# An LSTM feeding a spiking layer on one core: chunks of 4 steps, stationary weights for g and o, seeds multiplied in other steps

**Profiler page.** One profiled execution on the slowest core, in us unless ns is written; L12 is line 12 of the kernel. 1 busy time (PEld: TensorE's weight loads), 2 busy tenths in 40 slices (PEclk: granted clock), 3 DMA queues, 4 the chain that ended last, 5 costly groups with the idle time before them and its releaser, 6 DMA issues.

```text
span 2118.3 us, 258504 instructions
## 1 busy us (share of the span) xinstructions
PE 1608.3 (76%) x113228; PEld 1430.8 (68%) x113228; DVE 1774.0 (84%) x10524; ACT 744.5 (35%) x5122; POOL 559.4 (26%) x2575
## 2 busy tenths in 40 slices
PE   6777777777777777777777777777777777777776
PEld 5666666666666666666666666666666666666665
DVE  5888888888888888888888888888888888888886
ACT  2333333333333333333333333333333333333332
POOL 2222222222222222222222222222222222222222
PEclk7999999999999999999999999999999999999998
DMA  2000000000000000000000000000000000000000
GB/s 74 3 3 3 3 3 3 4 3 3 3 3 3 3 3 3 3 3 4 3 3 3 3 3 3 3 3 3 3 4 3 3 3 3 3 3 3 3 3 4
DMA packets 56722, 10.25 MB, mean 5 GB/s; under 512 B 55712, under 2 KB 55840, under 8 KB 56448
## 3 DMA queue, kind: packets, MB, share of 16 engines
q1 hardware_dynamic: 56160, 9.46, 2.4%
q10 hardware_dynamic: 544, 0.53, 0.1%
HBM read 7.87 MB, written 2.10 MB: 5 GB/s over the span
## 4 chain that ended last, share of the span: by engine, by line
DVE 70%; ACT 15%; issue 12%; PE 2%; DVEq 1%; DMA 0%; ACTq 0%; POOLq 0%; POOL 0%
DVE ft_ps L259 13%; DVE ot L272 10%; DVE rec L242 10%; DVE ft_ps L266 9%; DVE u L248 8%; ACT scan_add L339 6%; DVE c_half L284 5%; ACT tf L336 5%; DVE unit_ps L259 4%; DVE h_pad L278 3%; DVE spikes L251 3%; ACT scan_mul L342 3%; DVE scan_add L262 2%; DVE wy L237 1%; ACT ft_ps L347 1%
## 5 line engine op out<-in xcount | busy, mean ns | idle before, releaser
L172 PE MATMUL f_ps<-wh_sb,h_pad 128*16 128x64 f32 x16384 | 430.2, 223 | 492.0 <-DVE h_pad L278 488.6
L172 PEld LDWEIGHTS f_ps<-wh_sb,h_pad 128*16 128x16 f32 x16384 | 251.0, 96 | 660.1 <-DVE h_pad L278 656.4
L336 ACT ACTIVATE tf<-ft_ps 128x4 f32<-128x4 f32 x1024 | 178.2, 174 | 1224.8 <-DVE ft_ps L259 1224.8
L351 POOL TENSOR_TENSOR decay<-u,a_unit 128x4 f32<-128x4 f32 x1024 | 205.5, 201 | 1254.6 <-DVE u L248 1239.6
L182 PE MATMUL g_ps<-h_pad,wh_sb 128*32 128x2 f32 x32768 | 465.8, 173 | 1.1 <-issue 1.1
L172 PE MATMUL o_ps<-wh_sb,h_pad 128*16 128x64 f32 x16384 | 457.8, 222 | 0.9 <-issue 0.9
L172 PE MATMUL rec_ps<-v_sb,spikes 128*2 128x64 f32 x16416 | 451.3, 220 | 6.4 <-DVE spikes L251 6.4
L182 PEld LDWEIGHTS g_ps<-h_pad,wh_sb 128*32 128x32 f32 x32768 | 431.8, 112 | 3.6 <-issue 3.6
L172 PE MATMUL i_ps<-wh_sb,h_pad 128*16 128x64 f32 x16384 | 420.5, 220 | 2.2 <-issue 2.2
L259 DVE STREAM_TRANSPOSE ft_ps<-f_ps 128x64 f32<-128x64 f32 x1024 | 271.8, 265 | 48.7 <-PE f_ps L172 48.0
L172 PEld LDWEIGHTS rec_ps<-v_sb,spikes 128*2 128x2 f32 x16416 | 299.6, 85 | 8.7 <-DVE spikes L251 8.7
(11 more groups left out here) (79 smaller groups left out, 1737.8 us busy)
## 6 DMA issues: line engine op xcount, KB each, us to landing
x_seed<-x SPq DMA_DIRECT2D x128, 16.0 KB, 1.6
x_res<-x SPq DMA_DIRECT2D x128, 16.0 KB, 1.6
out<-out_unit SPq DMA_DIRECT2D x128, 16.0 KB, 1.4
wx_sb<-wx SPq DMA_DIRECT2D x1, 1024.0 KB, 6.5
wh_sb<-wh SPq DMA_DIRECT2D x1, 1024.0 KB, 8.6
bias_sb<-bias ACTq DMA_DIRECT2D x1, 384.0 KB, 4.2
wt_sb<-wt SPq DMA_DIRECT2D x1, 256.0 KB, 8.7
v_sb<-v SPq DMA_DIRECT2D x1, 256.0 KB, 9.3
```

What stands on the lines that cost most here:

```text
L172: last = nc.tensor.matmul(ps[C * j:C * j + rows, 0:HB], left(k), w[:, k, lo:lo + HB], start=start and k == 0, stop=k == HALVES - 1, skip_g ...
L336: nc.scalar.activation(by_half(tf[:, :]), batch_rows(ft_ps), ACT.Tanh, scale=0.5).then_inc(forget_parts, 1)
L351: nc.gpsimd.tensor_tensor(decay[:, :], u[:, :], a_unit[:, :], ALU.mult).then_inc(decay_ready, 1)
```

**Old kernel.**

| what | value |
|---|---|
| measured, median of 3 runs | 2122.19 us |
| the profiled execution's own time | 2120.12 us |
| its span | 2118.3 us |
| granted TensorE clock, mean | 0.987 |
| TensorE matmul, busy | 1608.3 us (76%), 113228 instructions |
| VectorE, busy | 1774.0 us (84%), 10524 instructions |
| ScalarE, busy | 744.5 us (35%), 5122 instructions |
| GpSimd, busy | 559.4 us (26%), 2575 instructions |
| chain that ended last | DVE 70%, ACT 15%, issue 12%, PE 2% |

**Computes.**

```python
# LSTM, 1024 steps
a = x_t @ Wx + b + prev_h @ Wh
i, f, o = sigmoid(a[:, :H]), sigmoid(a[:, H:2*H]), sigmoid(a[:, 2*H:3*H])
g = tanh(a[:, 3*H:])
next_c = f * prev_c + i * g
next_h = o * tanh(next_c)
# y = x + h; spiking layer, 1024 steps
a = clip(alpha, ALPHA_LO, ALPHA_HI)
ut = a * (ut - st) + (1 - a) * (y_t @ W.T + st @ Vz)   # Vz: V with a zero diagonal
st = (ut - 1.0 > 0)
# out = y + s
```

**Change tried.**

- Chunks have 4 steps, not 8, and the spiking layer runs 5 steps behind.
- o, like g, has its weights stationary and comes out by units. The transpose of o on VectorE is gone, and ScalarE takes the tanh of 4 columns and not of 64.
- The seeds are no longer written into the gates' banks by TensorE. The products of x and Wx of the next chunk are spread over steps 0, 1 and 2, into two banks of their own (gi_ps for g and then i, yfo_ps for y times W, f and then o), always with x stationary. f and i are copied out of there by ScalarE, g and o are transposed out of there by VectorE; GpSimd adds the bias, and ScalarE copies the four into the gates' banks at the end of step 3.
- x is loaded once for a chunk, and doubled by GpSimd; the halving of Wh is gone, and ScalarE's scales are halved.
- ScalarE takes g ahead of i.
- The transpose of f goes to SBUF, that of y times W is moved into step 1 behind the scan, and GpSimd's decay is apart from its drive. TensorE multiplies zeros in the first chunk and once in each step 3.
- The loops of VectorE and ScalarE go over 12 and 8 chunks for each round, and the preparation of the weights of the spiking layer is moved to GpSimd but for one of its parts.

The core of the diff follows. Lines taken away are mostly left out, since the functions of before are shown above.

```diff
 HALVES = HB // C
 GATES = 4
-F, I, O, G = (g * HID for g in range(GATES))
-ORDER = [1, 0, 2, 3]
+F, I, G, O = (g * HID for g in range(GATES))
+ORDER = [1, 0, 3, 2]
 ZW = GATES * HID
-STEPS = 8
+STEPS = 4
 ROWS = BATCH * STEPS
 CHUNKS = TIME // STEPS
-LAST = TIME - STEPS
 LAG = STEPS + 1
-EARLY = 2
-G_COLS = 32
-WARM_UPS, WARM_COLS = 24, 512
+EARLY = 1
+WARM_UPS, WARM_SEEDS, WARM_COLS = 14, 4, 512
+DVE_CHUNKS, DVE_FIRST, ACT_CHUNKS = 12, 4, 8
 KB = HALVES * BATCH
 ALPHA_LO = float(np.exp(-1.0 / 5.0))
 ALPHA_HI = float(np.exp(-1.0 / 25.0))
 THRESHOLD = 1.0
-PARTS = 3
...
+        def product_unit(ps, right, w, gate, cols):
             for m in range(HALVES):
                 for k in range(HALVES):
+                    for j in range(GROUPS):
+                        lo = gate + 128 * m + C * j
+                        last = nc.tensor.matmul(ps[C * j:C * (j + 1), m, cols], w[:, k, lo:lo + C], right(k),
                                                 start=False, stop=k == HALVES - 1, skip_group_check=True)
             return last
...
+        def pe_x(ps, gate, halves=range(HALVES)):
+            for k in halves:
+                for j in range(GROUPS):
+                    cols = wx_sb[:, k, gate:gate + HID]
+                    if gate in (F, I):
+                        cols = cols[:, HB * j:HB * (j + 1)]
+                    else:
+                        cols = cols.rearrange("p (m n) -> p m n", m=HALVES)[:, :, C * j:C * (j + 1)]
+                    last = nc.tensor.matmul(ps[C * j:C * j + ROWS, 0:HB], x_seed[:, k, :], cols,
+                                            start=k == 0, stop=k == HALVES - 1, skip_group_check=True)
+            return last
+        def pe_zeros(n, cols=WARM_COLS):
+            for i in range(n):
+                nc.tensor.matmul(rec_ps[0:C, 0:cols], idle_bf[:, 0:C], idle_bf[:, 0:cols], start=True, stop=True,
+                                 skip_group_check=True)
+        def pe_y(pe, t0):
+            pe.wait_ge(y_ready, t0)
+            pe.wait_ge(wt_ready, HALVES)
+            pe.wait_ge(o_turned, t0)
+            product(yfo_ps, ROWS, lambda k: y_new[:, k, :], wt_sb, True).then_inc(wy_summed, STEPS)
+        def pe_next(pe, s, t0, first=False):
+            if s == 0:
+                pe.wait_ge(x_doubled, t0 + 2 * STEPS)
+                pe.wait_ge(i_taken, t0)
+                pe_x(gi_ps, G, (0,))
+            if s == 1:
+                pe_x(gi_ps, G, (1,)).then_inc(g_multiplied, STEPS)
+                if not first:
+                    pe.wait_ge(wy_ready, t0)
+                pe_x(yfo_ps, F).then_inc(f_multiplied, STEPS)
+            if s == 2:
+                pe.wait_ge(f_taken, t0 + STEPS)
+                pe_x(yfo_ps, O).then_inc(o_multiplied, STEPS)
+                pe.wait_ge(g_turned, t0 + STEPS)
+                pe_x(gi_ps, I).then_inc(i_multiplied, STEPS)
...
+        def pe_rec(pe, s, vv, zeros=0):
             pe.wait_ge(s_ready, vv + 1 + EARLY)
+            pe_zeros(zeros)
             product(rec_ps, BATCH, lambda k: spikes[:, k, (s - 2) % STEPS, :], v_sb, True).then_inc(rec_summed, 1)
+        def pe_lstm(pe, t0, s, first=False):
+            t, at = t0 + s, BATCH * s
+            new = s == 0 and not first
+            pe.wait_ge(h_ready, t + 1)
+            if new:
+                pe.wait_ge(f_set, t0)
+            product(f_ps, ROWS, lambda k: h_left(s, k, at), wh_sb, False, F).then_inc(f_summed, 1)
+            if new:
+                pe.wait_ge(i_set, t0)
+            product(i_ps, ROWS, lambda k: h_left(s, k, at), wh_sb, False, I).then_inc(i_summed, 1)
+            if new:
+                pe.wait_ge(g_set, t0)
+            product_unit(g_ps, lambda k: h_of(s)[:, k, :], wh_sb, G, slice(at, at + BATCH)).then_inc(g_summed, 1)
+            if new:
+                pe.wait_ge(o_set, t0)
+            product_unit(o_ps, lambda k: h_of(s)[:, k, :], wh_sb, O, slice(at, at + BATCH)).then_inc(o_summed, 1)
+        def turn(unit, ps):
+            return nc.vector.transpose(unit.rearrange("p k r -> p (k r)"), ps[:, 0:HALVES * C])
...
+        def dve_lstm(dve, s, t0, spiking):
+            t = t0 + s
+            gate_o = by_half(to[:, :])
+            dve.wait_ge(f_summed, t + 1)
+            nc.vector.transpose(ft[:, :], f_ps[:, 0:HB]).then_inc(ft_ready, 1)
+            dve.wait_ge(i_summed, t + 1)
+            nc.vector.transpose(it_ps, i_ps[:, 0:HB]).then_inc(it_ready, 1)
+            if spiking and s == 0:
+                dve.wait_ge(y_ready, t)
             dve.wait_ge(forget_parts, 2 * (t + 1))
             nc.vector.scalar_tensor_tensor(out=scan_add[:, :, 2], in0=tf[:, :], scalar=1.0, in1=c_half[:, :],
                                            op0=ALU.add, op1=ALU.mult).then_inc(scan_parts, 1)
             dve.wait_ge(scan_parts, 3 * (t + 1))
+            nc.vector.tensor_tensor_scan(scan_flat, scan_mul[:, :, :].rearrange("p m s -> p (m s)"),
                                          scan_add[:, :, :].rearrange("p m s -> p (m s)"),
                                          0.0, ALU.mult, ALU.add).then_inc(c_ready, 1)
+            if spiking and s == 1:
+                dve_wy(dve, t0)
+            if s == 2:
+                dve.wait_ge(g_multiplied, t0 + STEPS)
+                dve.wait_ge(g_set, t0)
+                turn(g_next[:, :, :], gi_ps).then_inc(g_turned, STEPS)
+            if s == 3:
+                dve.wait_ge(o_multiplied, t0 + STEPS)
+                dve.wait_ge(o_set, t0)
+                turn(o_next[:, :, :], yfo_ps).then_inc(o_turned, STEPS)
             dve.wait_ge(o_ready, t + 1)
+            dve.wait_ge(tanh_ready, t + 1)
             nc.vector.scalar_tensor_tensor(out=h_of((s + 1) % STEPS), in0=gate_o, scalar=1.0,
                                            in1=by_half(c_tanh), op0=ALU.add, op1=ALU.mult).then_inc(h_ready, 1)
...
         def act_chunk(act, t0):
             for s in range(STEPS):
                 t = t0 + s
+                lo, hi = BATCH * s, BATCH * (s + 1)
                 def batch_rows(unit):
+                    return unit.rearrange("p (m r) -> p m r", r=C)[:, :, lo:hi]
+                if s == 2:
+                    act.wait_ge(f_multiplied, t0 + STEPS)
+                    act.wait_ge(f_set, t0)
+                    nc.scalar.activation(f_next[:, :], yfo_ps[:, 0:HB], ACT.Copy).then_inc(f_taken, STEPS)
+                if s == 3:
+                    act.wait_ge(i_multiplied, t0 + STEPS)
+                    act.wait_ge(i_set, t0)
+                    nc.scalar.activation(i_next[:, :], gi_ps[:, 0:HB], ACT.Copy).then_inc(i_taken, STEPS)
                 act.wait_ge(ft_ready, t + 1)
+                nc.scalar.activation(by_half(tf[:, :]), batch_rows(ft[:, :]),
+                                     ACT.Tanh, scale=0.25).then_inc(forget_parts, 1)
+                act.wait_ge(g_summed, t + 1)
+                nc.scalar.activation(by_half(scan_mul[:, :, 2]), g_ps[:, :, lo:hi],
+                                     ACT.Tanh, scale=0.5).then_inc(scan_parts, 1)
                 act.wait_ge(it_ready, t + 1)
                 nc.scalar.activation(by_half(scan_add[:, :, 1]), batch_rows(it_ps),
+                                     ACT.Tanh, scale=0.25).then_inc(scan_parts, 1)
                 act.wait_ge(o_summed, t + 1)
+                nc.scalar.activation(by_half(to[:, :]), o_ps[:, :, lo:hi],
+                                     ACT.Tanh, scale=0.25).then_inc(o_ready, 1)
                 act.wait_ge(c_ready, t + 1)
+                nc.scalar.activation(c_tanh, scan[:, :, 2], ACT.Tanh, scale=0.5).then_inc(tanh_ready, 1)
+            act.wait_ge(f_next_ready, t0 + STEPS)
+            nc.scalar.activation(f_ps[:, 0:HB], f_next[:, :], ACT.Copy).then_inc(f_set, STEPS)
+            act.wait_ge(i_next_ready, t0 + STEPS)
+            nc.scalar.activation(i_ps[:, 0:HB], i_next[:, :], ACT.Copy).then_inc(i_set, STEPS)
+            act.wait_ge(g_next_ready, t0 + STEPS)
+            nc.scalar.activation(g_ps, g_next[:, :, 0:ROWS], ACT.Copy).then_inc(g_set, STEPS)
+            act.wait_ge(o_next_ready, t0 + STEPS)
+            act.wait_ge(o_ready, t0 + STEPS)
+            nc.scalar.activation(o_ps, o_next[:, :, 0:ROWS], ACT.Copy).then_inc(o_set, STEPS)
...
         def pool_x(pool, t0):
+            nc.gpsimd.tensor_copy(x_keep[:, :, :], x_seed[:, :, :]).then_inc(x_kept, STEPS)
+            pool.wait_ge(x_in, 4 * t0 + 32)
+            pool.wait_ge(x_kept, t0 + STEPS)
+            nc.gpsimd.tensor_scalar(x_seed[:, :, :], x_load[:, :, :], 2.0, None,
                                     ALU.mult).then_inc(x_doubled, STEPS)
+        def pool_rows_bias(pool, rows, n, taken, ready, t0):
+            pool.wait_ge(taken, t0 + STEPS)
+            nc.gpsimd.tensor_tensor(rows[:, :], rows[:, :], bias_fi[:, n, :], ALU.add).then_inc(ready, STEPS)
+        def pool_unit_bias(pool, unit, n, turned, ready, t0):
+            pool.wait_ge(turned, t0 + STEPS)
+            nc.gpsimd.tensor_tensor(unit[:, :, 0:ROWS], unit[:, :, 0:ROWS],
```

(183 more changed lines are left out.)

227 lines of the change are left out of this document (77 added, 150 removed).

**Effect.** New time over old: 0.9959, so close to no change.

The kernel after took 2114.92 us, the median of 6 runs (2113.18 to 2116.54), beside 2123.02 us for the kernel before (2122.09 to 2126.87). The ratio is 0.9959, with a 95% interval of 0.9946 to 0.9971: 8 us, 0.4%, faster. The profiled execution took 2116.54 us, its span is 2114.7 us and the mean granted clock 0.991 (0.987 before).

What follows compares the result with a forecast made beforehand. The prediction took the dependent loop from h to h as the bound: 256 chunks of 7.8 us plus 30 us for start and end made 2027 us, shaded to 2018 us for overlapping intrusions, range 1955 to 2075.

Steps and rivals of the forecast that it cites:

- The loop from h to h bounds the kernel.: Whole kernel: a loop of dependent work, not one engine, sets the time; a plain step took 1.95 us before.
- With g ahead of i, the scan no longer waits for a second tanh behind i: ScalarE, each step: the scan is spared a second tanh, which came 0.07 us later in the kernel before.
- the 0.09 us taken off each step: Each step: reordering g and i and dropping o's transpose shorten it from 1.95 to 1.86 us.
- Without the transpose of o, h follows the tanh of c: VectorE, each step: h starts about 0.03 us after the tanh of c ends, not 0.07 us.
- A chunk of 4 at 7.8 us.: Each new chunk: four steps of 1.86 us plus 0.09, 0.07 and 0.2 us of added costs make 7.8 us.
- the 0.36 us charged: Added in each chunk: 0.09 us for three VectorE turns, 0.07 for the second h, 0.2 for two seed products.
- Two seed products: TensorE, each chunk: two seed products wait for a turn after the scan and delay the next f, 0.1 us each.
- Start and end at 30 us.: Outside the chunks: about 48 us before falls to 30, without halving of weights and with 5 trailing spike steps, not 9.
- The way to the slower side: Relay from TensorE into the banks comes late, stalling each chunk another 0.5 us: about 2150 us; slower given 0.09.
- its own sum of 2027: Whole kernel: 256 chunks of 7.8 us plus 30 us; shaded to 2018 us because some intrusions may overlap.

**Why the prediction was wrong.**

The forecast was 2018 us with a range of 1955 to 2075, faster; the kernel took 2114.92 us, faster by 8 us where 104 were forecast. The direction was right, the size was not. The main cause is the order of two waits on VectorE. The operation that makes h waits first for the tanh of o, done 0.2 us earlier, and then for the tanh of c, which is always last. With these two lines exchanged and nothing else the kernel took 2052.39 us, 62 us less; with both counted on one semaphore it took 2052.85 us; with one wait and a second put ahead of it, fulfilled about a microsecond before, 2113.04 us. The late wait, written last behind another, costs about 0.07 us in each step (h 0.10 us after the tanh of c, and 0.03 with the waits exchanged), and that lies on the loop from h to h. By the medians of the four steps of a chunk, the exchange gave 0.10, 0.07, 0.07 and 0.00 us: in the first step a collision on VectorE went too (last section), and in the last step a product on TensorE took the gain up (fifth point).

- **The loop from h to h bounds the kernel.** This held: taking these 0.07 us away moved the time by 62 us. The profile of the kernel before also held the warning: in the one step of a chunk with a second wait ahead of h, h started 0.11 us after its inputs were done, in the plain steps 0.03 us after the transpose of o.
- **"With g ahead of i, the scan no longer waits for a second tanh behind i": most of the 0.09 us taken off each step.** This step failed. It took g's sum for ready early, and it isn't: the last pass of g ends 1.12 us after h, and the tanh of g starts 1.21 us after h, just when i's transpose is done too. Either order then puts the second tanh at 1.28 and the scan at 1.48 us. With i ahead of g again on ScalarE the kernel took 2104.64 us, 10 us less and not some 61 us more (0.06 us in 1024 steps). With half of g's product left out the scan came 0.03 us earlier in the two middle steps of a chunk and 0.06 us in the last, and the kernel took 2064.66 us: there it is g's sum on TensorE that holds the scan. About 16 of those 50 us lie in the first step, where g's sum holds nothing.
- **"Without the transpose of o, h follows the tanh of c", by about 0.03 us instead of 0.07.** The mechanism was right, and the gap is 0.03 us as soon as the waits are in the better order: from the scan to h 0.42 to 0.43 us against 0.46 before. As the change was written the gap was 0.10 us, so that term turned from a gain into a loss of 0.03 us a step. The forecast priced the waits at nothing; this is the step that cost most.
- **A chunk of 4 at 7.8 us.** It was 8.00 us: 51 us over 256 chunks. With the waits exchanged it is 7.76 us, but not by the forecast's terms, so that its nearness is luck: the plain steps take 1.90 us and not 1.86, and what comes on top in a chunk is 0.17 us and not the 0.36 us charged.
- **Two seed products (x times Wx for the next chunk) that intrude on the next step's product for f by 0.1 us each.** One does: once the waits are exchanged, the seed product for i holds f of a chunk's last step by 0.11 us (0.32 us after h and not 0.21). The seed product for f, in the second step, holds nothing that shows (the next f comes 0.21 us after h). In the kernel as changed the delay is hidden in part (0.25 us), and the last step takes 2.00 us beside 1.97.
- **Start and end at 30 us.** Without 256 x 8.00 us and the loop's 24 us (next point) there remain 43 us of the span. The end became shorter by 5.6 us (10.4 us behind the start of the last h, 16.0 before), but at the 64th step the changed kernel is still 1.8 us behind.
- **The loop of VectorE was not priced at all.** A round of 48 steps ends with a jump that costs 0.68 us on the critical path, 20 times: 14 us. Some 10 us more go in single steps of 2.11 and 2.27 us that come back with the same period. Together that takes all of the 21 us that the shorter chunks give from the 64th step on (8.00 us for 4 steps, 16.175 us for 8 before). With 8 steps a round the kernel took 2138.14 us, so the long round is the better of the two. What the single long steps wait for stays open.
- **The way to the slower side, a late relay of 0.5 us a chunk, did not come.** No step waits for the copies into the banks: f of the new chunk starts 0.21 us after h and the last pass of g ends 1.12 us after it, as in plain steps.

The sum of the misses: 51 us for the chunks, 24 us for the loop, 13 us for start and end, and 9 us that the forecast took off its own sum of 2027: 97 us, the distance from 2018 to 2115. The order of the waits lies within the chunks: 0.24 us in each of 256, 62 us.

**What to carry to other kernels.**

Where one operation of VectorE on the critical loop waits for two semaphores, write the wait that ends last first, or count both on one semaphore, and compare the gap between the last producer's end and the operation's start with that of an operation with one wait. Before an order on one engine is changed, take from the trace when each operand is ready and not when its reader happened to start: a queue hides the true time behind whatever stood first. Price each jump back of a loop on an engine of the critical path, and count the jumps.

**What the runs showed of the hardware.**

- **Two waits on a VectorE operation.** With the late one written last, h started 0.10 us after the tanh's end; with the late one written first, or alone, 0.03 us. Only the number and the order of the waits were changed. The traces show where the time goes: the wait written last is an instruction of its own on VectorE's sequencer. With the late wait there, it started 0.04 us after the end of the tanh of c, took 0.02 us, and h started 0.04 to 0.05 us behind it, in over 95% of the 1024 steps; with the early wait there, it was over before the tanh of c ended in nearly all steps, and h mostly followed the tanh by 0.03 us. The Trainium skill, page "Perfetto Trace Analysis", section "Per-engine timelines", tells of a sequencer that decodes an instruction of VectorE and pushes it into a wait queue, while an instruction of the sequencer's own waits in the sequencer. The rows agree: the late wait was held in the sequencer, and the operation behind it started only afterwards.
- **A jump costs even where no instruction packet moves.** With 48 steps a round the jump of VectorE's loop cost 0.68 us and the instruction queue moved 130 packets; with 8 steps a round it still cost about 0.40 us, with 4 packets, none of them between 100 and 2000 us. From the end of the branch to the instruction after it there were 0.45 us in the long round and 0.20 us in the short one. By the Trainium skill, page "Runtime: NRT & Kernel Launch", section "Instruction fetch mechanics", a taken branch to code outside the window at hand stalls on a fetch. The short round shows a cost without a packet. For the long one the traces do not settle it: at the jump at 1036.8 no packet of that queue moved between 1036.4 and 1037.6, and VectorE went on at 1037.51.
- **A collision of VectorE and GpSimd.** In the first step of a chunk of the kernel after, u (VectorE, the state of the spiking layer) and y_new (GpSimd, x + h of a chunk) fall together:

```profile
1004.18 0.22 POOL L469 TENSOR_TENSOR y_new<-h_pad,x_keep 128x16 f32<-128x16 f32 x1 [0.26 <-DVE h_pad L353]
1004.19 0.23 DVE L311 TENSOR_TENSOR u<-rec,drive 128x4 f32<-128x4 f32 x1
```

  u takes 0.23 us and not 0.16, and ends just after y_new. With i ahead of g on ScalarE, y_new mostly started within 0.01 us of u or behind it, it took 0.25 us and u 0.16, and that step was 0.06 us shorter. The Trainium skill, page "SBUF — State Buffer", section "SBUF: two separate sides", says that VectorE and GpSimd share a pair of ports as an exclusive lock, which a VectorE operation with two SBUF inputs takes against a GpSimd operation that reads SBUF, and that the one that starts first has it for the whole instruction. The two rows agree. That this is what made i ahead of g 10 us faster was not tested by itself.
